# Four normalised inputs transposed by DMA as f16 halves instead of as f32 on TensorE

### What does this kernel compute?

```python
x = x + _layernorm(_L0_attn_ref(_layernorm(x), ...))   # state-space scan, N = 64
x = x + _layernorm(_L0_ffn_ref(_layernorm(x), ...))    # linear plus rank-32 correction
x = x + _layernorm(_L1_attn_ref(_layernorm(x), ...))   # attention, 1024 x 1024 scores, no causal mask
x = x + _layernorm(_L1_ffn_ref(_layernorm(x), ...))    # ternary weights, 256 -> 1024 -> 256, relu squared
```

### What does the change do?

All four kinds are split into f16 halves while they still lie in natural layout, and one DMA per pair of tiles transposes both halves at once. ScalarE writes the high half with the row scale applied (`*_hi`), VectorE computes scale times input minus the high half in one operation (`*_lo`), the sync queue transposes (`*_tr`). The halves go where the f32 normalised input lay, and the transposed buffers get the layout pair, half, k, 256 columns. The steps `*_norm`, `*_xT` and `l0_center` leave the lists; the centring of `l0` moves from ScalarE, after the norm, to VectorE, right after the statistics. The sync engine's work becomes a list of steps too, unrolled over the batches, in which a steady stage holds 16 transposes of probabilities and 16 of inputs. All the orders are new.

```diff
+SP_STEPS = steps("""
+    p_hi.0 p_lo.0 p_hi.1 l0_tr.0 l0_tr.1 p_hi.2 p_lo.1 l0_tr.2 l0_tr.3 p_lo.2 p_hi.3 p_lo.3 p_hi.4 p_lo.4 p_hi.5
+    p_lo.5 p_hi.6 p_hi.7 p_lo.6 p_lo.7 f1_tr.0 f1_tr.1 f0_tr.0 f0_tr.1 f0_tr.2 f1_tr.2 f1_tr.3 f0_tr.3 load.0
+    a_tr.0 a_tr.1 a_tr.2 a_tr.3 store.0 store.1
+""")
...
 PE_STEPS = steps("""
-    scores.0 scores.1 scores.2 l0_xT.0 l0_xT.1 scores.3 pv.0 l0_xT.2 l0_proj.0 l0_xT.3 scores.4 l0_proj.1 pv.1
-    scores.5 wo.0 scores.6 pv.2 scores.7 pv.3 pv.4 wo.1 pv.5 l0_out.0 l0_out.1 wo.2 pv.6 l0_out.2 f1_xT.0 pv.7
-    f1_xT.1 wo.3 low.0 f1_xT.2 l0_out.3 f0_xT.0 fc.0 fc.1 fc.2 f1_xT.3 f0_xT.1 fc.3 low.1 f0_out.0 f0_out.1 fc.4
-    fc.5 f0_xT.2 fc.6 fc.7 f0_xT.3 proj.0 f0_out.2 proj.1 f0_out.3 proj.2 a_xT.0 a_xT.1 proj.3 a_xT.2 a_xT.3 G.0
-    G.1 V.0 V.1
+    scores.0 scores.1 scores.2 scores.3 pv.0 scores.4 l0_proj.0 scores.5 pv.1 l0_proj.1 scores.6 scores.7 wo.0
+    pv.2 pv.3 pv.4 wo.1 pv.5 l0_out.0 l0_out.1 wo.2 pv.6 l0_out.2 l0_out.3 pv.7 low.0 f0_out.0 wo.3 fc.0 fc.1
+    fc.2 f0_out.1 fc.3 f0_out.2 low.1 f0_out.3 fc.4 fc.5 fc.6 fc.7 proj.0 proj.1 proj.2 proj.3 G.0 G.1 V.0 V.1
 """)
...
+        def parts(buf, j):
+            return buf[:, 2 * j:2 * j + 2, :].rearrange("p t d -> p (t d)").bitcast(F16) \
+                      .rearrange("p (l k t c) -> p l k t c", l=2, k=KD, t=2)
...
+                if step in ("l0_tr", "f0_tr", "a_tr", "f1_tr"):
...
+                    if kind == "a" and b > 0 and j == 0:
+                        sp.wait_ge(S_full, (b - 1) * NS + S_USE[("scores", 7)] + 1)
+                    sp.wait_ge(split[kind], b * 4 + j + 1)
+                    sp.dma_start_transpose(xT[:, j].rearrange("p l k (t c) -> p (l k t) c", t=2),
+                                           parts(xn, j).rearrange("p l k t c -> p (l k t c)")) \
+                      .then_inc(xT_in[kind][j], 16)
...
+                if step in ("l0_hi", "f0_hi", "a_hi", "f1_hi"):
...
+                    for h, t in slots(kind, j):
+                        last = act.activation(parts(xn, j)[:, HI, :, h, :], kd(x[:, t, :]), ACT.Copy,
+                                              scale=rs[kind][:, t:t + 1])
+                    last.then_inc(upper[kind], 1)
...
-                if step == "l0_center":
-                    act.wait_ge(normed["l0"], b * 4 + j + 1)
-                    for t in pair_tiles("l0", j):
-                        last = act.activation(xin[:, t, :], xin[:, t, :], ACT.Identity, bias=nm["l0"][:, t:t + 1])
-                    last.then_inc(l0_centered, 1)
...
+            def center(j):
+                for t in pair_tiles("l0", j):
+                    last = dve.tensor_scalar(xin[:, t, :], xin[:, t, :], mv["l0"][:, t, 0:1], None, ALU.subtract)
+                last.then_inc(l0_centered, 1)
+
+            def lower(b, kind, x, xn, j):
+
+                dve.wait_ge(upper[kind], b * 4 + j + 1)
+                for h, t in slots(kind, j):
+                    last = dve.scalar_tensor_tensor(out=parts(xn, j)[:, LO, :, h, :], in0=kd(x[:, t, :]),
+                                                    scalar=rs[kind][:, t:t + 1], in1=parts(xn, j)[:, HI, :, h, :],
+                                                    op0=ALU.mult, op1=ALU.subtract)
+                last.then_inc(split[kind], 1)
...
-                    F_wait(b, s, [("f0_xT", j)])
+                    if "f0" in BY_DMA:
+                        F_wait(b, s)
+                        landed(b, "f0", (j,))
+                    else:
+                        F_wait(b, s, [("f0_xT", j)])
```

More of the change, by code:

```diff
@@ L36 @@
 PE_FIRST = steps("""
[L37 to L40, removed]
+    ssm_T.0 wo_T.0 rank_T.0 lin.0 qk_v.0 o_T.0 l0_proj.0 l0_proj.1 u_T.0 v_T.0 big_T.0 u_fast.0 big_B.0 fc_T.0
+    fc_T.1 pr_T.0 pr_T.1 pr_scales.0 u_sum.0 l0_out.0 l0_out.1 h_T.0 l0_out.2 l0_out.3 h_B.0 f0_out.0 f0_out.1
@@ L60 @@
+    f0_out.0 f0_hi.3 f0_out.1 w_hi.4 f0_out.2 a_hi.0 f0_out.3 a_hi.1 a_hi.2 a_hi.3 G.0 G.1 V.0 V.1
 """)
 ACT_STEPS = steps("""
[L62 to L65, removed]
@@ L69 @@
+    l0_out.3 pv.7 low.0 f0_hi.1 f0_out.0 wo.3 f0_hi.2 f1_hi.2 fc.0 f0_hi.3 sq.0 f1_hi.3 fc.1 fc.2 sq_hi.0
+    f0_out.1 sq_hi.1 fc.3 sq.2 low.1 a_hi.0 sq_hi.2 f0_out.2 f0_out.3 sq_hi.3 fc.4 sq.4 fc.5 a_hi.1 sq_hi.4 fc.6
+    sq_hi.5 fc.7 sq.6 sq_hi.6 sq_hi.7 a_hi.2 a_hi.3 f1_norm_y.0 G.0 f1_norm_y.1 G.1 V.0 f1_norm_y.2 V.1
+    f1_norm_y.3
 """)
 ACT_LAST = steps("""
-    scores.0 p_hi.0 scores.1 p_hi.1 scores.2 p_hi.2 scores.3 p_hi.3 pv.0 pv.1 scores.4 wo.0 p_hi.4 pv.2 scores.5
-    p_hi.5 pv.3 scores.6 pv.4 p_hi.6 wo.1 scores.7 pv.5 p_hi.7 wo.2 pv.6 f1_xT.0 pv.7 f1_xT.1 wo.3 low.0 fc.0
@@ L75 @@
+    sq_hi.5 fc.7 sq.6 sq_hi.6 sq_hi.7 f1_norm_y.0 f1_norm_y.1 f1_norm_y.2 f1_norm_y.3
 """)
 DVE_FIRST = steps("""
[L77 to L80, removed]
@@ L81 @@
-    h_scale.0 f0_norm.0 l0_res.2 f0_norm.1 l0_res.3 f0_xT.0 f0_stat.2 f0_xT.1 f0_stat.3 f0_norm.2 f0_norm.3
-    f0_res.0 a_stat.0 f0_res.1 f0_xT.2 w_lo.2 f0_xT.3 a_stat.1 w_lo.3 a_norm.0 f0_res.2 w_lo.4 a_norm.1 a_stat.2
-    f0_res.3 a_xT.0 a_stat.3 a_norm.2 a_xT.1 a_norm.3 a_xT.2 a_xT.3 G.0 G.1 V.0 V.1
+    l0_stat.0 ssm_norm.0 l0_stat.1 l0_stat.2 take.0 A_coef.0 l0_stat.3 wo_center.0 l0_lo.0 l0_lo.1 l0_lo.2
+    w_lo.0 o_perm.0 l0_lo.3 v_norm.0 b_center.0 fc_scale.0 u_gate.0 lin_center.0 o_center.0 biggest.0 fc_sign.0
@@ L84 @@
+    pr_scale.0 delta.0 big_diag.0 scales.0 num.0 pr_sign.0 cum.0 u_parts.0 rden.0 z.0 s.0 w.0 xs.0 h_bound.0
+    v_parts.0 w_lo.1 l0_res.0 f0_stat.0 l0_res.1 f0_stat.1 h_one.0 f0_lo.0 h_scale.0 l0_res.2 f0_stat.2 f0_lo.1
+    l0_res.3 w_lo.2 f0_stat.3 f0_lo.2 f0_lo.3 f0_res.0 a_stat.0 f0_res.1 a_stat.1 a_lo.0 f0_res.2 a_stat.2
+    f0_res.3 a_stat.3 a_lo.1 a_lo.2 a_lo.3 w_lo.3 w_lo.4 G.0 G.1 V.0 V.1
 """)
 DVE_STEPS = steps("""
-    l0_stat.0 scores.0 l0_stat.1 l0_stat.2 scores.1 l0_norm.0 l0_norm.1 p_lo.0 scores.2 l0_norm.2 l0_stat.3
@@ L92 @@
[L92 to L95, removed]
+    l0_stat.0 scores.0 l0_stat.1 scores.1 l0_lo.0 p_lo.0 l0_stat.2 scores.2 l0_lo.1 p_lo.1 rinv.0 l0_stat.3
+    scores.3 rinv.1 l0_lo.2 p_lo.2 l0_lo.3 scores.4 p_lo.3 scores.5 rinv.2 pv.0 p_lo.4 rinv.3 scores.6 pv.1
@@ new lines @@
+    p_lo.5 rinv.4 delta.0 cum.0 scores.7 num.0 a_res.0 pv.2 rden.0 pv.3 z.0 s.0 pv.4 rinv.5 w.0 f1_stat.0 xs.0
+    a_res.1 pv.5 p_lo.6 f1_stat.1 rinv.6 rinv.7 f1_lo.0 l0_res.0 p_lo.7 f0_stat.0 a_res.2 l0_res.1 f1_lo.1 pv.6
+    f0_lo.0 f0_stat.1 l0_res.2 l0_res.3 f1_stat.2 f0_stat.2 pv.7 low.0 f0_lo.1 f0_stat.3 a_res.3 f1_stat.3
+    f1_lo.2 f0_lo.2 f0_lo.3 f1_lo.3 f0_res.0 sq_lo.0 a_stat.0 f0_res.1 low.1 sq_lo.1 a_stat.1 a_lo.0 sq_lo.2
+    sq_lo.3 f0_res.2 f0_res.3 a_stat.2 sq_lo.4 a_stat.3 sq_lo.5 proj.0 sq_lo.6 sq_lo.7 a_lo.1 a_lo.2 proj.1
@@ L96 @@
+    a_lo.3 proj.2 f1_ystat.0 f1_ystat.1 f1_ystat.2 proj.3 G.0 f1_ystat.3 G.1 V.0 V.1
 """)
 DVE_LAST = steps("""
[L98 to L101, removed]
@@ L102 @@
-    sq_lo.5 proj.0 sq_lo.6 sq_lo.7 f1_ystat.0 proj.1 f1_ystat.1 proj.2 f1_ystat.2 proj.3 f1_ystat.3
+    scores.0 scores.1 p_lo.0 rinv.0 scores.2 scores.3 p_lo.1 p_lo.2 rinv.1 rinv.2 pv.0 pv.1 scores.4 p_lo.3
+    scores.5 rinv.3 rinv.4 p_lo.4 pv.2 a_res.0 scores.6 f1_stat.0 scores.7 f1_lo.0 rinv.5 p_lo.5 rinv.6 pv.3
+    pv.4 p_lo.6 a_res.1 pv.5 f1_stat.1 p_lo.7 f1_lo.1 a_res.2 rinv.7 pv.6 f1_stat.2 pv.7 f1_lo.2 low.0 a_res.3
+    f1_stat.3 f1_lo.3 sq_lo.0 low.1 sq_lo.1 sq_lo.2 sq_lo.3 sq_lo.4 sq_lo.5 proj.0 sq_lo.6 sq_lo.7 f1_ystat.0
@@ L103 @@
+    proj.1 f1_ystat.1 proj.2 f1_ystat.2 proj.3 f1_ystat.3
 """)
@@ L114 @@
+    a_ystat.2 l0_ystat.1 f0_stat.0 l0_ystat.2 l0_ystat.3 f0_stat.1 f1_stat.2 f0_stat.2 a_ystat.3 f0_stat.3
+    f1_stat.3 f0_ystat.0 sq.1 f0_ystat.1 a_stat.0 sq.3 f0_ystat.2 f0_ystat.3 a_stat.1 sq.5 sq.7 a_stat.2
+    a_stat.3 f1_ystat.0 f1_ystat.1 f1_add.0 f1_ystat.2 f1_add.1 f1_add.2 f1_ystat.3 f1_add.3
 """)
 POOL_LAST = steps("""
-    a_ystat.0 f1_stat.0 keep.0 a_ystat.1 f1_stat.1 a_ystat.2 f1_stat.2 a_ystat.3 f1_stat.3 sq.1 sq.3 sq.5 sq.7
-    f1_ystat.0 f1_ystat.1 f1_add.0 f1_ystat.2 f1_add.1 f1_ystat.3 f1_add.2 f1_add.3
+    a_ystat.0 keep.0 f1_stat.0 a_ystat.1 f1_stat.1 a_ystat.2 f1_stat.2 a_ystat.3 f1_stat.3 sq.1 sq.3 sq.5 sq.7
@@ new lines @@
+    f1_ystat.0 f1_ystat.1 f1_add.0 f1_add.1 f1_ystat.2 f1_ystat.3 f1_add.2 f1_add.3
+""")
+SP_FIRST = steps("""
+    l0_tr.0 l0_tr.1 l0_tr.2 l0_tr.3 f0_tr.0 f0_tr.1 f0_tr.2 f0_tr.3 a_tr.0 load.0 a_tr.1 a_tr.2 a_tr.3
+""")
+SP_STEPS = steps("""
+    p_hi.0 p_lo.0 p_hi.1 l0_tr.0 l0_tr.1 p_hi.2 p_lo.1 l0_tr.2 l0_tr.3 p_lo.2 p_hi.3 p_lo.3 p_hi.4 p_lo.4 p_hi.5
+    p_lo.5 p_hi.6 p_hi.7 p_lo.6 p_lo.7 f1_tr.0 f1_tr.1 f0_tr.0 f0_tr.1 f0_tr.2 f1_tr.2 f1_tr.3 f0_tr.3 load.0
+    a_tr.0 a_tr.1 a_tr.2 a_tr.3 store.0 store.1
@@ L118 @@
+""")
+SP_LAST = steps("""
+    p_hi.0 p_lo.0 p_hi.1 p_lo.1 p_hi.2 p_lo.2 p_hi.3 p_lo.3 p_hi.4 p_lo.4 p_hi.5 p_lo.5 p_hi.6 p_lo.6 p_hi.7
+    f1_tr.0 p_lo.7 f1_tr.1 f1_tr.2 f1_tr.3 store.0 store.1
 """)
```

(145 more changed lines are left out.)

63 lines of the change are left out of this document (27 added, 36 removed).

### What did one profiled run look like?

How to read it: one execution, slowest core, us unless ns; L and a number is a source line. 1 busy time by engine, 2 the same in 40 slices (tenths; PEclk the granted TensorE clock), 3 DMA queues, 4 the chain that set the end, 5 groups by cost and what they waited for, 6 DMA issues and landing times.

```text
span 584.0 us, 9697 instructions
## 1 busy us (share of the span) xinstructions
PE 501.3 (86%) x3222; PEld 342.3 (59%) x3222; DVE 437.5 (75%) x1047; ACT 355.1 (61%) x691; POOL 225.0 (39%) x380
## 2 busy tenths in 40 slices
PE   2874576999889998899889988998899989997993
PEld 2634354556675696367655775566756965674463
DVE  6779666497997886778986874979978866575562
ACT  4677233279647953698449834796479536462872
POOL 3540233021154684302354845211546841022236
...
DMA packets 76303, 29.54 MB, mean 51 GB/s; under 512 B 70482, under 2 KB 72932, under 8 KB 76260
## 3 DMA queue, kind: packets, MB, share of 16 engines
q1 hardware_dynamic: 76260, 28.93, 22.5%
...
## 4 chain that ended last, share of the span: by engine, by line
PE 56%; DVE 20%; ACT 10%; issue 8%; DMA 2%; POOL 2%; SPq 1%; POOLq 0%; DVEq 0%; ACTq 0%
PE ps_S L663 24%; PE ps_T L663 12%; PE ps_F L663 6%; DVE nmax L1405 3%; PE ps_T L769 3%; PE ps_F L671 3%; DVE pre L1335 2%; PE ps_F L716 2%; PE ps_T L773 2%; DVE p_part L1390 2%; DMA pT<-p_part 2%; ACT pr L971 1%; DVE st_l L1273 1%; DVE on L1416 1%; PE ps_T L671 1%
## 5 line engine op out<-in xcount | busy, mean ns | idle before, releaser
L663 PE MATMUL ps_S<-xT_a,gT 128*128 128x512 f16 x384 | 87.5, 379 | 6.7 <-issue 5.0
L663 PE MATMUL ps_S<-xT_b,t_fc 128*128 128x512 f16 x256 | 68.7, 392 | 3.7 <-DVE tT L1401 3.7
L663 PEld LDWEIGHTS ps_S<-xT_a,gT 128*128 128x128 f16 x384 | 36.8, 98 | 49.4 <-issue 6.5
L769 PE MATMUL ps_T<-vv,pT 128*128 128x256 f16 x512 | 61.2, 273 | 2.9 <-DVE on L1416 2.9
L663 PE MATMUL ps_T<-t_pr,r 128*128 128x256 f16 x512 | 58.0, 273 | 0.2 <-DVE r L1432 0.2
L769 PEld LDWEIGHTS ps_T<-vv,pT 128*128 128x128 f16 x512 | 49.7, 98 | 12.9 <-DVE on L1416 3.9
L663 PEld LDWEIGHTS ps_T<-t_pr,r 128*128 128x128 f16 x512 | 50.0, 98 | 6.5 <-issue 0.7
L971 ACT ACTIVATE pr<-ps_S,nmax,c_qk 128x1024 f32<-128x1024 f32 x32 | 38.4, 1200 | 25.2 <-DVE nmax L1408 25.1
L671 PE MATMUL ps_F<-ident,xn_f 128*128 128x128 f32 x192 | 32.8, 305 | 17.8 <-DVE xn_f L1286 8.3
L1405 DVE TENSOR_REDUCE nmax<-ps_S 128x1 f32<-128x1024 f32 x32 | 38.8, 1213 | 9.3 <-PE ps_S L663 9.3
L898 ACT ACTIVATE xn_f<-ps_F 128x256 f32<-128x256 f32 x64 | 24.1, 386 | 35.6 <-PE ps_F L716 19.3
...
## 6 DMA issues: line engine op xcount, KB each, us to landing
...
pT<-p_part SPq DMA_TRANSPOSE x64, 3.2
...
```

Source lines behind the costliest of these rows:

```text
L663: last = pe.matmul(dst, lhsT, rhs, start=(n == 0), stop=(n == len(terms) - 1))
L769: pe.matmul(out, pT[:, j % 2, HI, q, :], vv[:, r, q, :], start=(q == 0 and r == HI), stop=False)
```

### How fast was the old version?

| what | value |
|---|---|
| time, median of 3 (lowest, highest) | 583.98 us (583.19, 584.12) |
| profiled execution: time, span | 585.86 us, 584.0 us |
| granted TensorE clock, mean | 0.929 |
| TensorE busy | 501.3 us (86%) |
| VectorE busy | 437.5 us (75%) |
| ScalarE busy | 355.1 us (61%) |
| GpSimd busy | 225.0 us (39%) |
| DMA queue 1, share of 16 engines | 22.5% |
| chain that ended last | PE 56%, DVE 20%, ACT 10%, issue 8%, DMA 2%, POOL 2% |

### Did it help?

The kernel now needs 3.9% less time.

The changed kernel takes 559.91 us, the median of four runs (557.91 to 563.42), beside 583.59 us for the kernel before on the same chip. The ratio is 0.9607, with a 95% interval of 0.956 to 0.9654: 4% faster (it is not formed from the two medians, whose quotient is 0.9594).

What follows compares the result with a forecast made beforehand. TensorE was taken to bound the steady batches. From 584 us, 21.6 us came off for three steady stages and 1 us was added, giving about 563 us, 8 times in 10 between 549 and 580 us.

Steps and rivals of the forecast that it cites:

- What TensorE saves: Steady batches: 64 f32 transposes gone, 9.6 us of busy TensorE, three quarters on the path, 7.2 us; three stages give 21.6 us.
- its quarter: Steady stages: only three quarters of TensorE's 9.6 us counted as gain, because VectorE is close behind.
- VectorE and ScalarE: Per batch: VectorE loses about 21 us, gains 13.4 us and about 2.8 us, 4 us lighter; ScalarE some 3 us heavier.
- Room on the DMA side: 32 DMA transposes per batch instead of 16, 3.2 us each to landing, fit: engines move data a quarter of the stage.
- The first stage: Stage from 60.0 to 100.6 us: two exposed hops lose about 3 us against 2 us of transposes saved.
- The last stage: Last stage of the kernel: comes out about even.
- The other side: In-order sync queue exposes 16 landings of 3.2 us: 51 us against 38 us saved, near 597 us; slower 0.11.

### Why was the prediction right?

The forecast was 563 us, between 549 and 580 us; 559.9 us was measured. The main cause is that TensorE, which binds the steady stages, was relieved of 64 f32 transposes per batch. With the same number of f32 transposes put back into the changed kernel, waited for by nobody and everything else left alone, the time went from 559.9 to 585.3 us, 25.4 us, against 583.6 us of the kernel before. The orders are the other condition, and the forecast's sum had no term for them: the same data path in the steps' old order took 676.6 us, and leaving 36 of the 64 transposes out of the kernel before, in its old orders, gained only a third to a half of their time (3.8 to 5.7 us of 11.9). The closeness of the forecast is partly luck, as the next point shows.

- **What TensorE saves.** The forecast took 9.6 us of busy time per batch, three quarters of it on the path, 7.2 us per steady stage. Both factors missed and cancelled, which is luck. A transpose costs 0.11 us (four of them held back the next product by 0.44 us), so a batch saves 7.0 us. The busy time of a group counts it to its last end (0.60 us for four), although the next matmuls already run by then. And all of it came through: at clock 1.00 a steady stage went from 123.2 to 115.9 us, 7.3 us. VectorE, 98.1 us busy in that stage, did not take its quarter. Over the three stages 21.6 us were forecast and 17.7 us measured in the traced execution of 563.42 us; two of its stages ran at clocks of 0.96 and 0.97, and with the same instructions the one at 0.97 took 2.8 us longer than the one at 1.00. What lowers the clock in one stage and not in the next stays open.
- **VectorE and ScalarE.** VectorE was to be 4 us lighter per stage (the forecast's own terms give 4.8 us) and came out 1.9 us lighter. The fused subtraction takes 0.476 us, not 0.42, which is 1.8 us for 32. The centring was counted rightly, 0.35 us against a median of 0.37 us, but one instruction of it took 1.43 us, and one squaring instruction outside the change 2.11 us instead of 0.42 us, 2.8 us together; both lay beside a GpSimd instruction of about that length. A like instruction of 2.1 us stood in the kernel before at another place (`r`, normally 1.2 us), so part of this was there already. ScalarE was to be 3 us heavier and was 1.5 us heavier. Neither moved the sum.
- **Room on the DMA side.** The forecast said that 32 transposes per batch fit because the DMA engines move data a quarter of the time. The conclusion held and its ground did not. The engines have room, but each transpose holds the sync queue for 1.25 us, the same at a quarter of the size: 16 more small ones in each of three batches took the kernel from 559.9 to 589.7 us with hardly any more traffic (the DMA engines' share went from 38.8% to 39.6%). The 32 now in a stage, an estimated 40 us of queue time in 116 us, leave little slack where they stand close together.
- **The first stage** (preparation and first front, up to the first product of G). About 3 us lost on two longer hops and 2 us saved were forecast, 1 us in all; it came out 0.7 us shorter (100.7 to 99.9 us). Two landings are on the chain, as forecast, but the last hop is 3 us longer, not 1 to 2, and it ends an idle time of TensorE of 11.6 us. From the start of the high half at 93.45 us to the product of G at 99.94 us are 6.5 us; before, norm, transpose and two copies took 3.3 us (97.41 to 100.67 us). The critical chain of the changed kernel shows why (start, length, what):

```profile
93.45 0.92 ACT xn_f L970 x2
...
94.39 0.89 DVE xn_f L1355 x2
95.28 1.24 SPq L540
...
96.56 3.23 DMA xT_a<-xn_f
```

  The transpose ahead was still being issued, which adds 1.24 us to the 3.23 us of the last one's landing. What paid for it was the `f0` products ahead: they ran from 77.7 to 88.4 us instead of 76.8 to 91.7 us. While they ran the granted clock rose from 0.50 to 1.00: the first pair of tiles took 3.16 us and the last 1.71 us, where the kernel before, at clocks of 0.55 to 0.61, needed 5.11 us for the first two pairs and 5.59 us for the last two. Why it rose then was not isolated, so that this stage came out near the forecast is luck too.
- **The last stage.** "About even" was mis-sized: it took 108.2 us instead of 112.2 us. TensorE's busy time there fell by 3.7 us (96.3 to 92.6 us), while its idle time stayed (15.9 and 15.6 us). The 16 transposes of the last input that are gone from it are worth 1.8 us at 0.11 us each; the granted clock of 0.98 instead of 0.96 is worth about the rest (an estimate: 2% of 94.5 us, 1.9 us).
- **The other side.** The forecast held that landings exposed by the in-order sync queue could bring 597 us. That sum set the landings of one batch (16 times 3.2 us, 51 us) against the saving of four (38 us); for four batches they would be 205 us, so the danger was priced far too low. The mechanism is real: in the old orders TensorE waited 18.5 us for landings of split inputs in one steady stage, and the kernel took 676.6 us. The new lists avoid it, with no wait for a split input in the steady stage from 334.7 us.
